# Two attention layers on one core: TensorE's two masked/unmasked branches nested, and each large read of the stacks put behind a unit's row of maxima

## What was changed

TensorE's branches: before, each part tests `masked != 0` and has the masked loop first and the unmasked loop in the Else. After, the test is `== 0`, the unmasked loop stands first, and the second test stands inside the first one's body. The slots of the large reads are chosen anew, by the slots at which the rows of maxima are transposed (`ROWS_AT`): one read between two rows, at most 4 slots behind the rows. By these formulas the reads of batches 1 to 3 of layer 0 go from slots 41, 97 and 161 to 40, 104 and 168, and those of units 16 to 23 from 177, 185, 241, 288, 305, 320, 345 and 361 to 186, 200, 253, 288, 305, 320, 336 and 352. The second layer norm of the last batch is centred 3 slots earlier (`centre_at`, 317 to 314). At the start the loads of `cols` come behind, and TensorE waits for `wq0` alone before q0, the sync queue likewise before the first mask; TensorE waits for the other small loads before the flag.

```diff
@@ -116,8 +116,13 @@
     return t if 1 <= t % UNIT_SLOTS <= 9 else UNIT_SLOTS * -(-t // UNIT_SLOTS) + 1
 
 
+def affine_slots(t):
+
+    return AFFINE if t < L1_SLOT else AFFINE - 2
+
+
 def centre_at(t):
-    return affine_at(t) + AFFINE + 4
+    return affine_at(t) + affine_slots(t) + (4 if t < L1_SLOT else 3)
 
 
 def parts_of(n):
@@ -267,6 +272,22 @@
     return t if t < UNIT_SLOTS else outside(t, 4, MAX_AT + 1)
 
 
+ROWS_AT = sorted(AT["m", n] for n in range(len(UNITS)))
+
+
+def rows_before(t):
+    return sum(m <= t for m in ROWS_AT)
+
+
+def between(t):
+
+    if t >= L1_SLOT + LB - UNIT_SLOTS:
+        return outside(t, 2, MAX_AT + 1)
+    while t - ROWS_AT[rows_before(t) - 1] > 4:
+        t += 1
+    return t
+
+
 def reads():
 
     first = {}
@@ -277,13 +298,13 @@
         c = n - L1_FIRST
         used = n - CS + 1 if c >= CS else (B - 2 + c - 1) * NU[0] if c >= 2 else 0
         made = max(write_at(SPLIT[key, b]) for key in ("q1", f"k1_{u}"))
-        first[1, n] = max(used * UNIT_SLOTS + LB if used else 0, made + 8 + 2 * u)
+        first[1, n] = max(used * UNIT_SLOTS + LB if used else 0, made + (8 if b < B - 1 else 4) + 2 * u)
     at, taken = {}, set()
     for key in sorted(first, key=first.get):
-        t = outside(first[key], 2, MAX_AT + 1)
-        while (t - MAX_AT - 2) // UNIT_SLOTS in taken:
-            t = outside(t + 1, 2, MAX_AT + 1)
-        taken.add((t - MAX_AT - 2) // UNIT_SLOTS)
+        t = between(first[key])
+        while rows_before(t) in taken:
+            t = between(t + 1)
+        taken.add(rows_before(t))
         at[key] = t
     return at
 
@@ -435,7 +456,7 @@
             h, t = divmod(c // HALVES, QT) if layer == 0 else divmod(c, QT)
             return half, h, t
 
-        W_COUNT = (5, 1, 1, 3, 1, 2, 1)
+        W_COUNT = (4, 1, 1, 3, 1, 2, 1, 1)
         s_w = [sem(f"weights_in{i}") for i in range(len(W_COUNT))]
         s_mask = sem("first_mask_in")
         s_mask2 = sem("other_masks_in")
@@ -551,7 +572,7 @@
             return sum(16 * HALVES if UNITS[k][0] == 0 else 16 for k in range(n % 2, n + 1, 2))
 
 
-        MOMENTS = {**{(0, b): AT["w0", b] + 1 for b in range(B)}, **{(1, b): affine_at(AT["w0", b]) + AFFINE for b in range(B)},
+        MOMENTS = {**{(0, b): AT["w0", b] + 1 for b in range(B)}, **{(1, b): affine_at(AT["w0", b]) + affine_slots(AT["w0", b]) for b in range(B)},
                    **{(2, b): AT["w1", b] + (b < B - 1) for b in range(B)}}
         CENTRE = {**{(0, b): affine_at(AT["w0", b]) for b in range(B)}, **{(1, b): centre_at(AT["w0", b]) for b in range(B)},
                   **{(2, b): AT["w1", b] + (NORM_AT if b < B - 1 else 1) for b in range(B)}}
@@ -707,7 +728,7 @@
             load_ctx(0)
             load_xT(0)
             sp.wait_ge(s_w[6], 16 * W_COUNT[6])
-            sp.wait_ge(s_w[0], 16 * W_COUNT[0])
+            sp.wait_ge(s_w[7], 16 * W_COUNT[7])
             mask_rows = mask.rearrange("b (t p) k -> p (b t) k", p=P)
             sp.dma_start(mk[:, 0:QT], mask_rows[:, 0:QT]).then_inc(s_mask, 16)
             for i in range(FIRST):
@@ -1013,10 +1034,10 @@
 
             act.dma_start(wk0[:, 0:C * KF[0]].rearrange("p (c n) -> p c n", c=C),
                           Wk0.rearrange("(c p) n -> p c n", p=P)).then_inc(s_w[6], 16)
-            load(0, wq0, Wq0.rearrange("(c p) n -> p c n", p=P))
-            load(0, col, cols)
+            load(7, wq0, Wq0.rearrange("(c p) n -> p c n", p=P))
             for h in range(HALVES):
                 load(0, colk[h * HALF:(h + 1) * HALF], cols[0:HALF])
+            load(0, col, cols)
             load(0, ident, eye)
             load(1, wv, Wv.rearrange("(c p) n -> p c n", p=P))
             act.dma_start(kmcol8[:], keymaskT).then_inc(s_km, 16)
@@ -1272,7 +1293,7 @@
                 elif n == "q0":
                     if a == 0:
                         if b == 0:
-                            pe.wait_ge(s_w[0], 16 * W_COUNT[0])
+                            pe.wait_ge(s_w[7], 16 * W_COUNT[7])
                         pe.wait_ge(s_xT, 16 * (b + 1))
                     ins = queries(m, wq0, xTs, a)
                 elif n[0] == "v":
@@ -1287,6 +1308,7 @@
                     o = int(n[-1])
                     ins = keys(m, lambda c: wk1[:, c, o * P:(o + 1) * P], b, a)
                 elif n == "flag":
+                    pe.wait_ge(s_w[0], 16 * W_COUNT[0])
                     pe.wait_ge(s_fl, 1)
                     ins = pe.transpose(m[0:1, 0:P], mabs[:, 0:1], ident[:])
                 elif n == "all":
@@ -1378,13 +1400,18 @@
                 dense(n, b, a)
             for i in range(WARM):
                 warm()
-            for i, (n, first, last) in enumerate((("flag", 0, BATCH_SLOTS), ("all", BATCH_SLOTS, END))):
-                emptied(pe, 0, n)
-                masked = pe.value_load(flag[0:1, i:i + 1].bitcast(I32))
-                with pe.If(masked != 0):
-                    attention(True, first, last)
+            emptied(pe, 0, "flag")
+            first_masked = pe.value_load(flag[0:1, 0:1].bitcast(I32))
+            with pe.If(first_masked == 0):
+                attention(False, 0, BATCH_SLOTS)
+                emptied(pe, 0, "all")
+                masked = pe.value_load(flag[0:1, 1:2].bitcast(I32))
+                with pe.If(masked == 0):
+                    attention(False, BATCH_SLOTS, END)
                 with pe.Else():
-                    attention(False, first, last)
+                    attention(True, BATCH_SLOTS, END)
+            with pe.Else():
+                attention(True, 0, END)
 
 
 # ---- launch: one core; inputs and outputs as the reference has them ----
```

## The computation

```python
q, k, v = x @ Wq + bq, ctx @ Wk + bk, ctx @ Wv + bv          # per head
attn = softmax(q @ k.T / sqrt(HD) + mask)                    # mask: all zeros in the inputs
x = layernorm((attn @ v) @ Wo + bo + x)                      # layer 0
...
h = attention(layernorm(x), ctx, keymask) @ Wc + cb + x      # layer 1
out = h + gelu(layernorm(h) @ fc + fcb) @ proj + pb
```

## The kernel as it stood

| what | value |
|---|---|
| time, median of 3 runs (lowest to highest) | 475.62 us (475.12 to 478.7) |
| the profiled execution's own time | 473.48 us |
| its span | 471.7 us |
| TensorE matmul busy | 429.2 us (91%) |
| VectorE busy | 312.0 us (66%) |
| ScalarE busy | 300.5 us (64%) |
| 16 DMA engines, share of span, main queue | 30.4% |
| chain that ended last, by engine | PE 67%, ACT 9%, DVE 9%, DMA 7%, issue 5% |
| TensorE's mean granted clock | 0.978 |

### Its profile

The page is one execution under the profiler, slowest core; times in us unless marked ns, Lnnn a source line. Parts: engine busy times, 40 slices in busy tenths (PEclk is TensorE's granted clock), DMA queues, the critical chain, the costliest instruction groups (busy, mean ns, idle before and its releaser), DMA issues.

```text
span 471.7 us, 7521 instructions
## 1 busy us (share of the span) xinstructions
PE 429.2 (91%) x2702; PEld 194.7 (41%) x2702; DVE 312.0 (66%) x584; ACT 300.5 (64%) x589; POOL 128.5 (27%) x216
## 2 busy tenths in 40 slices
PE   7898997999989999499899898999989999899886
PEld 3444332323223223023233232545555566466675
DVE  5298774878987778377689875796768775630210
ACT  3127774878678876258776676668768657867220
POOL 6334550332343240253305603042301010010010
PEclk9999998999999999779999998999999999999999
DMA  6795594226010445210233124733220300000000
GB/s 192 188 327 159 160 206 135 57 69 102 25 30 21 107 107 168 74 39 30 69 105 113 48 69 103 242 116 105 69 80 28 105 13 14 2 13 13 0 22 24
DMA packets 37676, 41.83 MB, mean 89 GB/s; under 512 B 4384, under 2 KB 32548, under 8 KB 36548
## 3 DMA queue, kind: packets, MB, share of 16 engines
q1 hardware_dynamic: 35276, 39.95, 30.4%
q10 hardware_dynamic: 2360, 1.34, 1.0%
HBM read 25.39 MB, written 15.60 MB: 87 GB/s over the span
## 4 chain that ended last, share of the span: by engine, by line
PE 67%; ACT 9%; DVE 9%; DMA 7%; issue 5%; ACTq 1%; SPq 1%; POOLq 0%; POOL 0%; DVEq 0%
PE sc L1176 12%; PE outp L1228 11%; PE st L1196 6%; PE outp L1231 5%; DVE mx L901 5%; PE st L1202 5%; PE misc L1338 5%; PE misc L1345 4%; ACT pt L1034 4%; PE misc L1252 3%; DMA stack<-qd 3%; PE misc L1246 3%; PE misc L1282 3%; PE misc L1310 3%; DMA stack<-mrows 3%
## 5 line engine op out<-in xcount | busy, mean ns | idle before, releaser
L901 DVE TENSOR_REDUCE mx<-sc 128x1 f32<-128x512 f32 x384 | 246.1, 684 | 92.3 <-PE sc L1176 91.8
L1034 ACT ACTIVATE pt<-st 128x512 f32<-128x512 f32 x256 | 145.8, 600 | 73.4 <-PE st L1196 72.5
L1176 PE MATMUL sc<-stack 48*128 48x512 bf16 (+1 forms) x320 | 105.7, 391 | 8.6 <-issue 3.9
L1034 ACT ACTIVATE pt<-st,kmcol 128x512 f32<-128x512 f32 x128 | 85.3, 690 | 39.3 <-PE st L1202 38.5
L1196 PE MATMUL st<-stack 51*128 51x512 bf16 x256 | 85.0, 396 | 12.6 <-DMA stack<-mrows 6.4
L1228 PE MATMUL outp<-pt,vs 128*9 128x512 f32 x512 | 69.9, 619 | 0.0
L1176 PEld LDWEIGHTS sc<-stack 48*128 48x128 bf16 (+1 forms) x320 | 22.8, 95 | 80.6 <-DVE mx L901 58.4
L809 POOL CAST mparts<-mx 128x16 bf16<-128x16 f32 x24 | 5.1, 214 | 163.3 <-DVE mx L901 163.0
L1196 PEld LDWEIGHTS st<-stack 51*128 51x128 bf16 x256 | 18.4, 94 | 39.8 <-ACT pt L1034 28.1
L1231 PE MATMUL outp<-pt,vs 128*17 128x256 f32 x512 | 34.5, 382 | 0.0
L1338 PE MATMUL misc<-fT,wmlp 128*128 128x256 f32 x128 | 31.6, 381 | 0.9 <-ACT g L1139 0.9
(11 more groups left out here) (105 smaller groups left out, 465.4 us busy)
## 6 DMA issues: line engine op xcount, KB each, us to landing
kd<-parts SPq DMA_DIRECT2D x48, 128.0 KB
qd<-parts SPq DMA_DIRECT2D x45, 128.0 KB
ks<-kd SPq DMA_DIRECT2D x4, 800.0 KB
stack<-kd SPq DMA_DIRECT2D x4, 800.0 KB
stack<-qd SPq DMA_DIRECT2D x6, 384.0 KB, 6.8
cxT<-in_ctxT SPq DMA_DIRECT2D x4, 512.0 KB, 5.4
qs<-qd SPq DMA_DIRECT2D x4, 400.0 KB
stack<-qd SPq DMA_DIRECT2D x4, 400.0 KB
```

Source lines behind the costliest of these rows:

```text
L901: dve.tensor_reduce(mx[:, n % 2, c:c + 1], sc[k % SR][:], AX.X, ALU.max, negate=True).then_inc(s_sr, 1)
L1034: act.activation(pt[:, s % 3, j, :], stb[k % TR][:], ACT.Exp, bias=bias).then_inc(s_ex, 1)
L1176: ins = pe.matmul(sc[k % SR][:], left, right, start=True, stop=not more)
```

## Timing with the edit

The kernel now needs 2.8% less time.

The changed kernel takes 460.62 us (median of 4 runs, 460.03 to 461.3) against 475.37 us (median of 4 runs, 470.42 to 478.7): a ratio of 0.9724, with a 95% interval of 0.9648 to 0.980. The profiled execution took 461.0 us, with a span of 459.2 us against 471.7 us. The kernel before scatters by 8 us and the changed one by 1.3 us.

The account below looks back on a forecast made before the run. TensorE was taken to bound the kernel (429 of 472 us busy). Gains 3.0 + 6.1 + 1.1 + 2.3 + 0.5 = 13.0 us, less 1.3, leave 11.7: 475.6 to 463.9 us, predicted as 464, range 460 to 469 us.

Parts of the forecast that it names:

- A stall that is removed comes off the end nearly whole: Attention stages: where TensorE stands still the other engines do too, so a removed stall shortens the end by nearly its length.
- The branch gives 3.0 us, and the register read stays as the rest of the gap: Slot 64, between TensorE's program parts: of 3.34 us idle, about 3.0 us comes back; the remaining register read stays.
- The wait for the rows, 6.1 us, goes: At 195.95 us: TensorE's 6.13 us wait for rows of maxima behind two large reads goes, giving 6.1 us.
- The earlier reads of the last two layer 1 units give 1.1 us: Layer 1, units 22 and 23: reads 9 slots earlier remove 0.68 us and nearly as much again, 1.1 us together.
- The slower matmuls behind the two stalls give 2.3 us: Behind both long stalls: value product groups take 1.45 and 1.89 us instead of 1.05; both tails estimated at 2.3 us.
- The earlier start gives 0.5 us: Kernel start: perhaps 0.5 us gained, since ScalarE still waits for all small loads.
- 1.3 us are lost elsewhere, chiefly at the read that comes right behind a write of parts and close before the next rows: Deduction of 1.3 us for slack lost elsewhere, chiefly the read moved from slot 241 to 253.
- the two large terms: The wait for rows of maxima near 195.95 us, 6.1 us, and the branch gap at slot 64, 3.0 us.

## Looking back

### Why the prediction was right, and where its sum was off

The cause of the gain is idle time of TensorE, taken away at two places. The larger is the order in the sync engine's queue. Before, the two reads of the first layer 1 units (2400 KB in four transfers, by the sizes that the profile's page lists) stood ahead of the 48 small rows of maxima of the eleventh layer 0 unit, which the next shifted scores need. The rows' first packet started 6.9 us behind their issue and their last ended 9.5 us behind it, and TensorE waited 6.13 us, with VectorE and ScalarE idle as well. After, the rows go first, have landed 2.3 us behind their issue, and the wait is not there. With those two reads alone moved the kernel took 468.07 us against 474.72 us; with them alone put back, in the changed kernel, it took 473.60 us against 460.62 us and TensorE waited 11.64 us. The second place is a taken jump over the masked program: TensorE stood still for 3.34 us near 72 us, between the two parts of its loop. With the nested branches alone the kernel took 470.95 us against 474.72 us. With the branches put one behind the other again, in the changed kernel, it took 465.70 us against 460.62 us, with a gap of 3.97 us, 1.2 us of which is the register read. In the two main traces the lead of the changed kernel grows by 7.64 us at the first place and 4.80 us at the second, 12.44 us of the 12.47 us between them.

Point by point:

- **A stall that is removed comes off the end nearly whole.** Right in the traces: the lead gained behind each of the two long stalls, 4.80 and 7.64 us, is not given back to a later wait for data. The median times show it less sharply, as the runs of one program lie apart by about as much as the smaller stall.
- **The branch gives 3.0 us, and the register read stays as the rest of the gap.** Right about the jump, wrong about the rest: all 3.34 us went. The branch instruction took 4.29 us before and 0.06 us after; the register read, 0.37 us before and 0.31 us after, lies under matmuls that still run and was no part of the gap. A test that falls through took 0.06 to 0.10 us, and of the first jump of before, 3.94 us, only 0.56 us showed behind 31 warm-up matmuls. The changed kernel has its own jump, 3.67 us at 452.26 us, beneath the last 32 matmuls (449.14 to 456.28 us), where it costs nothing. The Trainium skill, Runtime: NRT & Kernel Launch, section Instruction fetch mechanics, says that a taken branch to a target outside the prefetched instructions must fetch them first. The traces agree: a packet of 16 KB of the instruction queue started at 72.9 us, 1.9 us into the jump of 4.29 us, and the changed kernel, whose test falls through there, had none before 77.1 us. The packet took 0.9 us; what fills the rest of the jump no run shows.
- **The wait for the rows, 6.1 us, goes.** Right: 6.13 us before, none after. The size was that of one trace: with the nested branches alone the profiled run waited 2.50 us there. In the Trainium skill, DMA: Bandwidth & Descriptors, section Two DMAs through the same engine are not ordered, descriptors of one queue of a DMA engine start in order. The traces agree: behind the large reads the rows' first packet started 6.9 us after its issue, and 1.4 us after it where they went first.
- **The earlier reads of the last two layer 1 units give 1.1 us.** 1.44 us in the traces, all at the first scores of these units, where the waits of 0.68 and 0.42 us went. Ahead of it, between 310 and 341 us, 0.82 us went the other way, which the prediction did not have. The loss comes with the part of the change that moves the reads and centres the last second norm 3 slots earlier: the kernel with that part alone shows the same 0.82 us, and the kernels with the nested branches alone or with two reads moved show none. The norm and its queries lie in that stretch; no run moves the centring alone.
- **The slower matmuls behind the two stalls give 2.3 us.** Low by 0.7 us: 4.80 less 3.34, and 7.64 less 6.13, make 3.0 us. The clock of the rest of the run was not in the sum. Stretches at half clock (1.2 of 2.4 GHz) stand elsewhere too, behind shorter idle times (0.90 us before the one at 284.8 us in the kernel before, 1.10 us before the one at 220.7 us in the changed one). In the two traces the changed kernel lost 1.15 and 2.18 us to two new ones and won 1.5 us from an old one. Its four runs had a granted clock of 0.981 to 0.989, those of the kernel before mostly 0.971 to 0.978.
- **The earlier start gives 0.5 us.** Not seen. 0.96 us were gained at the first scores and lost again by about 52 us, where the clock fell to half at 39.8 us, which it had not in the trace of before. With the old start the changed kernel took 461.12 us (458.67 to 462.67) against 460.62 us, no difference that can be told, and its clock fell there too.
- **1.3 us are lost elsewhere, chiefly at the read that comes right behind a write of parts and close before the next rows.** This step failed as to the place: the read was issued at 248.73 us behind that write, the next rows at 256.14 us, and all waits for rows in the whole changed kernel sum to 1.2 us, matmuls and weight loads counted together. In the traces 2.4 us were lost elsewhere: 1.25 us net to stretches at half clock, 0.82 us between 310 and 341 us and 0.3 us at the end. So a deduction was due, but not for the reason that was given for it.

So 460.62 us lies at the lower edge of the range of 460 to 469 us, 0.6 us inside it and 3.4 us below the predicted 464 us. The mechanisms of the two large terms are shown; that the time fell inside the range is partly luck. Of the 3.4 us the traces show only 0.9: they differ by 12.5 us where 11.6 us was forecast. A further 0.25 us is that the kernel before took 475.37 us and not 475.62 us. The other 2.3 us stand in no pair of traces: the traced run of the kernel before took 473.48 us, 1.9 us below its median, and that of the changed kernel 461.0 us, 0.4 us above its own.

What stays open is how the gain divides. By median times the nested branches gave 3.8 us when they were the only change, and undoing them in the changed kernel cost 5.1 us. But the changed kernel with its old start (461.12 us) and the kernel with all the moved reads alone (462.18 us) differ by the branches only, and by 1.1 us. The trace of the latter has its gap of 3.20 us all the same; three of its four runs had a granted clock of 0.993 to 0.996, where the four of the former had 0.981 to 0.993. So the 3.3 us of idle time are shown; how much of it the end keeps, these runs do not settle, as their clocks differ.

All moved reads together gave 12.5 us, the two of the first layer 1 units alone 6.7 us. Of the other 5.8 us the traces show little: the earlier reads of the last two units give 1.4 us and the stretch ahead of them takes 0.8 us. Most of the rest goes with the clock (0.993 to 0.996 in three of four runs, against 0.978 to 0.989 with two reads moved), but no run separates which of the other moved reads keeps it up, if one does. The parts don't add up either: 3.8 us for the branches and 12.5 us for the reads make 16.3 us, where the whole change gave 14.8 us; the interval of the reads' part alone is about 4 us to either side.

### What to carry to other kernels

A small transfer that the next matmul waits for must not stand behind large reads in one queue: place each large read directly behind the small one, one between two, and look at what has been issued ahead of it: with another read and a write moved right ahead of the same two reads the wait grew from 6.13 to 11.64 us. In an engine's program, put the form that runs on the fall-through side of every test, and let the jump come where the engine has queued work to hide it. Read the flag into its register while matmuls are still queued: there the read cost nothing, and behind a taken jump 1.2 us. When such a stall goes, the trace gives back some more than its length (4.80 us for 3.34, 7.64 us for 6.13), as the matmuls behind it ran at half clock. The median time can show less.

### What was not expected of the hardware

A taken jump of TensorE's sequencer over the masked program took 3.94, 4.29, 3.98 and 3.67 us at the places told here, and 3.3 to 4.4 us in all the traces of this case, against 0.06 to 0.10 us for a test that falls through. The Trainium skill, Advanced Engine Details and Errata, section Control Flow Timing, has about 0.108 us for a compare-and-branch; the tests that fell through agree with it, the jumps over the masked program do not, and for those the measurement decides.

The time of one and the same program went with its granted clock by some us: with the old start the changed kernel ran in 462.67 us at 0.981 and in 458.67 us at 0.993.
